# The operands of four layernorm sums staged by VectorE instead of ScalarE and GpSimd, in a two-layer sequence model

### What does this kernel compute?

```python
def _layernorm(x, axis=-1, eps=1e-5):
    m = jnp.mean(x, axis=axis, keepdims=True)
    v = jnp.var(x, axis=axis, keepdims=True)
    return (x - m) / jnp.sqrt(v + eps)
...
    # layer 0: a gated scan h_t = c_t*h_{t-1} + v_t over time, then out = layernorm(h)*gamma + beta + x
    x = x + _L0_attn_ref(_layernorm(x, axis=-1), ...)
    # MLP 1024 -> 4096 -> 1024 with weights rounded to 8 bits (fake quantization) and low-rank terms
    x = x + _L0_ffn_ref(_layernorm(x, axis=-1), ...)
    # layer 1: RWKV time mixing (two scans over time)
    x = x + _L1_attn_ref(_layernorm(x, axis=-1), ...)
    # three 1024 x 1024 products and a tanh
    x = x + _L1_ffn_ref(_layernorm(x, axis=-1), ...)
```

### Which lines change?

In `ln_stream_stats` the copy (ScalarE) and the square (GpSimd) of a tile become a copy and a square on VectorE, one after the other, and the matmuls wait for VectorE alone. The two calls of `ln_stats` with stage "sg" lose that argument and so take the other branch of the function, which stages one tile at a time on VectorE; the first layernorm has used that branch already.

```diff
                         at = tmax(slot_mm[si % 2], tok)
-                        k.dep(["scalar"], at=at or None)
-                        def cst(s, sb=sb, src=src):
-                            s.activation(sb[:, 0:512], src, AF.Copy)
-                            s.mark()
-                        k.S(cst)
-                        k.dep(["gpsimd"], at=at or None)
-                        def sqg(g, sb=sb, src=src):
-                            g.tensor_mul(sb[:, 512:1024], src, src)
-                            g.mark()
-                        k.G(sqg)
-                        k.dep(["tensor"], ["scalar", "gpsimd"])
+                        k.dep(["vector"], at=at or None)
+                        def cst(v, sb=sb, src=src):
+                            v.tensor_copy(sb[:, 0:512], src)
+                            v.tensor_mul(sb[:, 512:1024], src, src)
+                            v.mark()
+                        k.V(cst)
+                        k.dep(["tensor"], ["vector"])
...
         lnh_rows = ln_stats(lambda kk, n: HD[kk][:, n * NSZ:(n + 1) * NSZ],
-                            lambda kk, n: scan_done[kk], EX[0], EX[1],
-                            stage="sg")
+                            lambda kk, n: scan_done[kk], EX[0], EX[1])
...
         ln2_rows = ln_stats(lambda kk, n: Hr[kk][:, n * NSZ:(n + 1) * NSZ],
-                            lambda kk, n: comb_done[(kk, n)], EX[0], EX[1],
-                            stage="sg")
+                            lambda kk, n: comb_done[(kk, n)], EX[0], EX[1])
```

### What did one profiled run look like?

How to read it: one execution, slowest core, us unless ns; L and a number is a source line. 1 busy time by engine, 2 the same in 40 slices (tenths; PEclk the granted TensorE clock), 3 DMA queues, 4 the chain that set the end, 5 groups by cost and what they waited for, 6 DMA issues and landing times.

```text
span 3203.7 us, 23423 instructions; the slowest of 8 cores (3173.0 to 3203.7 us)
## 1 busy us (share of the span) xinstructions
PE 1409.4 (44%) x7364; PEld 722.1 (23%) x7364; DVE 1328.4 (41%) x1494; ACT 762.3 (24%) x984; POOL 343.2 (11%) x252
## 2 busy tenths in 40 slices
PE   3054432012023037878878771216506545230985
PEld 0021110000012025555555550002202211000332
DVE  3866652853899950000000000375484521015222
ACT  0033333013011003322332223404504410160002
POOL 0300013322300000000000002350040000132000
PEclk9987765555566568899889895558758877555997
DMA  7224420420233320000000027110010023823016
GB/s 171 79 79 120 123 86 0 122 75 0 32 109 106 105 70 18 27 27 21 11 24 27 27 37 152 59 53 0 1 39 0 1 62 99 154 93 105 1 28 170
DMA packets 86040, 201.15 MB, mean 63 GB/s; under 512 B 13424, under 2 KB 29808, under 8 KB 83104
## 3 DMA queue, kind: packets, MB, share of 16 engines
q1 hardware_dynamic: 69168, 165.77, 18.0%
q0 software_dynamic: 14736, 19.20, 4.1%
q10 hardware_dynamic: 2016, 14.68, 1.3%
HBM read 178.97 MB, written 39.85 MB: 68 GB/s over the span
## 4 chain that ended last, share of the span: by engine, by line
DVE 35%; PE 22%; DMA 19%; ACT 13%; issue 7%; POOL 1%; SPq 1%; DVEq 1%; ACTq 0%; POOLq 0%
PE PB L38 22%; DVE SC L38 12%; DVE X L38 9%; DMA E<-SP 7%; ACT L38 5%; DVE E L38 5%; DMA SC<-SP 5%; ACT SC L38 4%; DVE XB L38 3%; DVE H L38 3%; DMA AT<-SP 2%; ACT X L38 2%; DVE MX L38 2%; DVE AT L38 2%; DMA E<-WPRT 2%
## 5 line engine op out<-in xcount | busy, mean ns | idle before, releaser
L38 ACT ACT_TABLE_LOAD x270 | 346.4, 1283 | 2426.4 <-PE PB L38 1307.2
L38 PE MATMUL PB<-XB,X 128*128 128x256 bf16 (+1 forms) x2304 | 356.3, 304 | 316.8 <-DVE X L38 120.8
L38 PE MATMUL PB<-E,H 128*128 128x256 bf16 (+1 forms) x2176 | 288.6, 294 | 199.2 <-DVE H L38 136.4
L38 PE MATMUL PB<-XB,H 128*128 128x512 bf16 x896 | 229.7, 415 | 262.8 <-DVE X L38 156.3
L38 DVE TENSOR_SCALAR SC<-PB,QS,SMT 128x256 f32<-128x256 f32 x64 | 34.8, 544 | 713.4 <-PE PB L38 494.3
L38 PE MATMUL PB<-SC,ONESB 128*128 128x512 bf16 x320 | 156.9, 613 | 370.1 <-ACT SC L38 193.2
L38 PEld LDWEIGHTS PB<-XB,X 128*128 128x128 bf16 x2304 | 217.2, 103 | 417.9 <-issue 342.3
L38 PE MATMUL PB<-X,H 128*128 128x512 bf16 x512 | 145.2, 454 | 319.0 <-DVE ABACK L38 113.7
L38 PEld LDWEIGHTS PB<-E,H 128*128 128x128 bf16 x2176 | 215.3, 101 | 264.3 <-issue 230.4
L38 PEld LDWEIGHTS PB<-XB,H 128*128 128x128 bf16 x896 | 90.0, 105 | 402.8 <-issue 326.1
L38 DVE TENSOR_SCALAR E<-PB 128x512 f32<-128x512 f32 x40 | 24.4, 680 | 316.1 <-PE PB L38 316.1
(11 more groups left out here) (130 smaller groups left out, 1926.2 us busy)
## 6 DMA issues: line engine op xcount, KB each, us to landing
AT<-WFCT SPq DMA_DIRECT2D x32, 512.0 KB, 4.2
E<-WFCT SPq DMA_DIRECT2D x32, 512.0 KB, 4.7
AT<-WPRT SPq DMA_DIRECT2D x32, 512.0 KB, 3.3
E<-WPRT SPq DMA_DIRECT2D x32, 512.0 KB, 3.3
AT<-SP SPq DMA_DIRECT2D x32, 512.0 KB, 3.7
E<-SP SPq DMA_DIRECT2D x32, 512.0 KB, 3.7
E<-SP SPq DMA_DIRECT2D x56, 256.0 KB, 5.8
X<-XT SPq DMA_DIRECT2D x2, 4096.0 KB, 31.1
```

The source lines that it names most:

```text
L38: ins = f(*args, **kw)
```

### How long did it take before?

| | before |
|---|---|
| median of 3 runs (lowest to highest) | 3209.55 us (3205.71 to 3265.32) |
| the profiled execution: its time / its span | 3205.25 us / 3203.7 us |
| busy: TensorE matmul | 1409.4 us (44%) |
| busy: VectorE | 1328.4 us (41%) |
| busy: ScalarE | 762.3 us (24%), of it 270 table loads 346.4 us |
| busy: GpSimd | 343.2 us (11%) |
| chain that ended last | VectorE 35%, TensorE 22%, DMA 19%, ScalarE 13% |

### Faster or slower?

The edit saved 2.8% of the run time.

The changed kernel takes 3118.57 us (median of 10 runs, 3109.76 to 3128.79), the kernel before 3210.21 us in the same comparison (10 runs). The ratio is 0.9724, 95% interval 0.9706 to 0.9741: 2.8% faster. Single executions can be some per cent slower whatever the kernel, with a lower granted clock on one die (3246.01 us beside 3204.25 to 3213.61 for the kernel before, clock 0.69 beside 0.72); the ratios in this document leave such runs out, the medians do not.

The account below looks back on a forecast made before the run. The prediction took the staging loop of ScalarE, GpSimd and TensorE, with VectorE waiting, to bound the four passes. Savings of 25 + 33 + 25 = 83 us off 3209.55 gave about 3126 us, range 3110 to 3148.

Parts of the forecast that it names:

- The sum of the four passes: All four changed layernorm passes: 25 us after h, 33 before the MLP, 25 in both streamed ones, 83 us off.
- the pace of the first layernorm: First layernorm, already in the new form: a tile every 1.27 us; 32 tiles and a tail make 42 us.
- The turn of a ring slot: Streamed layernorms: a round falls from 9.07 to 7.5 us, 8 rounds saving 12.5 us for each pass.
- The strongest way to the other side: Streamed passes: loads land later than 3.74 us, giving nothing; kernel 3151 us; chance of ending within 2% 0.13.
- What the passes lose the kernel loses: After both resident waits: everything is VectorE's own work in program order, so the passes' saving reaches the kernel whole.
- hide behind: First layernorm: a tile's two matmuls of 1.01 us are hidden behind VectorE's staging at 1.27 us a tile.

### Why was the prediction right?

The forecast was 3126 us, in a range of 3110 to 3148; measured are 3118.57 us, where the kernel before took 3210.21.

**The main cause.** The four layernorm sums were paced by their staging and its hand-over to TensorE (the two streamed ones by their loads besides), with VectorE waiting: 295.7 us in all, of which 212.1 are left, and the 83.6 us between are the whole difference of the profiled spans (79.5 us on the mean core). The medians differ by 91.6 us; the profiled execution of the changed kernel was the slowest of its ten, and the 8 us beyond the four passes are not placed. What made the old passes long was how their loops were cut, not their engines: in the two resident passes two tiles at a time took both staging buffers, and in all four each ScalarE step began with a table load of 1.28 us. With the old engines kept but one tile at a time and one table load for each pass, the kernel took 3112.13 us, the same as the change within the intervals (ratio to the kernel before 0.9712, interval 0.9685 to 0.9739; the change 0.9724, interval 0.9706 to 0.9741). With VectorE staging in pairs the two resident stretches went back from 42.8 and 42.2 to 67.0 us each, and the kernel to 3190.74 us (ratio 0.994, interval 0.9907 to 0.9972).

**Both floors had to go.** In the layernorm before the MLP, where the old loop took 75.1 us, splitting the pairs alone left 67.9, dropping the table loads alone left 71.8, and both together left 43.9. The single savings of 7.2 and 3.3 us make 10.5 of the 31.2: each edit lays open the other floor at once. The streamed passes had no pairs, and there the one table load for each pass was enough (76.0 to 64.3 and 77.2 to 64.6 us).

**The sum of the four passes: right.** 25 + 33 + 25 = 83 us were forecast (the pass over h, the one before the MLP, and the two streamed ones), from VectorE's waits and the pace of the first layernorm, which already had the new form; measured are 24.6 + 32.9 + 26.1 = 83.6. The turn of a ring slot was to be 7.5 us and is 7.48 in the turn shown, in which two small misses cancel: the load takes 3.94 us where 3.74 were put, the staging and sums 3.54 where 3.75 were put. The strongest way to the other side, loads that come so much later when all cores ask faster that the streamed passes give nothing, did not happen: the median load into that slot went from 3.7 to 3.8 us.

**What the passes lose the kernel loses: right.** The reason given, that everything behind the sums is VectorE's own work in order, says too much: VectorE goes on with the mean and deviation and then waits for ScalarE's part of them (7.22 us after the layernorm of h), and later for loads. What the step needs is that the work behind the sums waits for them and moves up whole, and it did: the stretches between the passes kept their length within 2 us (157.0 to 156.2 and 1189.1 to 1187.5 us). About 8 us came back in the time mixing of the profiled execution (736.3 us before, 744.7 after), where VectorE waits for loads of the residual (VectorE's idle time before these additions: 169.7 us on core 3 before, 180.5 after). With the old engines in the better order the same stretch was 735.3 us, and with VectorE staging the resident passes in pairs and the streamed ones as in the change 737.9 us, though the streamed passes of both were as short; so the staging does not bring it, and what lengthened it in that one execution stays open.

**One step was wrong for the passes that changed, without harm to the number:** that the two matmuls "hide behind" VectorE's staging at 1.27 us a tile. In the first layernorm, where this was read, the chain of waits goes through the two in turn, so that neither hides (kernel before, 49 to 88 us, shares by engine and tile):

```profile
by line: PE PB L38 43.6%; DVE SC L38 37.2%; issue 17.8%; DVEq L115 2.2%
```

In the changed passes it is TensorE that sets the pace. The first fence is of the kernel before, 740 to 760 us, the second of the kernel after, 690 to 700 us, both before the MLP:

```profile
by line: PE PB L38 39.7%; ACT L38 26.2%; ACT SC L38 23.2%; issue 13.1%; ACTq L115 0.8%
```

```profile
by line: PE PB L38 86.5%; issue 19.6%
```

Before, the chain ran through the sums, the table loads (26.2%) and ScalarE's copies in turn; after, through TensorE alone. The timeline of the kernel after has its pace:

```profile
694.30 1.01 PE L38 MATMUL PB<-SC,ONESB 128*128 128x512 bf16 x2 [0.28 <-PE PB L38]
...
695.57 1.01 PE L38 MATMUL PB<-SC,ONESB 128*128 128x512 bf16 x2 [0.26 <-PE PB L38]
```

TensorE works 1.01 us, waits 0.26 us for its own end, and starts again: 1.27 us. This wait stands in the kernel: `K.body` lets every step of an engine begin with a wait for that engine's step before. VectorE alone would be quicker. At the start of the same pass, with both buffers free, it begins a tile 1.13 us after the one before:

```profile
666.85 0.43 DVE L38 CAST SC<-H 128x512 bf16<-128x512 f32 x1
...
667.98 0.43 DVE L38 CAST SC<-H 128x512 bf16<-128x512 f32 x1
```

That is why it hardly matters which engine stages once a tile's staging fits beside TensorE's 1.27 us, VectorE's 1.13 or GpSimd's square of 1.04 us. The estimate stood because the first layernorm ran at that same 1.27 us. Whether the sums would be quicker with many tiles in one step of TensorE was not tried.

**Table loads.** In this kernel ScalarE's Copy is reloaded whenever it stands in a new body, though nothing else ran on ScalarE in between: splitting 32 pairs into 64 bodies raised the loads from 270 to 302, merging them into 2 lowered them to 240. Merging also spares ScalarE the start of each step, 0.19 us of idle ahead of each load of 1.28 us where the pairs were split; the runs do not part the two. The Trainium skill, "ScalarE activation tables: per-element evaluation and per-set limits", section "Table sets in the compiler and the runtime", says that the compiler's back end places the table loads per block; the counts agree. The Trainium skill, "GPSIMD Engine Reference", section "Elementwise — side-by-side cycle accounting", has GpSimd 1.96 times slower than VectorE in an fp32 add of two tensors of 2048 columns; here, for squares of 512 columns written as bf16, it is 1.04 to 0.68 us, 1.5 times, and as the run with the old engines shows, it costs nothing here.

### What carries over to other kernels?

Before moving work to a faster engine, look at what the slow loop waits for: buffers that two tiles take at once, and a table load in front of every ScalarE step, can cost more than the engine's own speed: here the old engines, ordered otherwise, took 3112.13 us and the faster one 3118.57. Floors hide each other, so an edit that removes one of two may show 3 of 31 us; test the two together before dropping either. A pass elsewhere in the same kernel that already has the new form gives the price of the change, and the chain of waits, not who is busy beside whom, tells which engine sets that price, and whether it is the same one in both passes.

### What did the runs show of the hardware that was not expected?

VectorE's operations took longer while GpSimd worked on two SBUF inputs. Timeline of the kernel before, after the layernorm of h, VectorE's rows and then GpSimd's:

```profile
569.40 1.56 DVE L38 TENSOR_TENSOR SC<-SC,E 128x512 f32<-128x512 f32 x1
571.08 1.29 DVE L38 TENSOR_SCALAR SC<-SC,SMT 128x512 f32<-128x512 f32 x1
...
574.86 0.69 DVE L38 TENSOR_TENSOR SC<-SC,E 128x512 f32<-128x512 f32 x1
575.66 0.55 DVE L38 TENSOR_SCALAR SC<-SC,SMT 128x512 f32<-128x512 f32 x1
```

```profile
568.64 1.78 POOL L38 TENSOR_TENSOR SC<-H,E 128x512 f32<-128x512 f32 x1 [34.19 <-ACT E L38]
570.56 1.52 POOL L38 TENSOR_TENSOR SC<-SC,E 128x512 f32<-128x512 f32 x1
```

The same VectorE multiplication takes 0.69 us alone and 1.56 us beside GpSimd's, and the scaling behind it, with one SBUF tensor as input, 0.55 and 1.29 us. The Trainium skill, "SBUF — State Buffer", section "SBUF: two separate sides", says that the two engines take turns, an instruction at a time, on a pair of SBUF ports that VectorE's operations need in a two-port mode or with two SBUF inputs; these rows agree as far as they go. No run here shows in which mode the scaling ran, or takes GpSimd's work away to test the cause. A split with VectorE's copies beside GpSimd's squares was not tried.

The sums' matmuls did not run faster where the granted clock was higher. Busy time of the engines in two stretches of the kernel after, the first layernorm's sums and those before the MLP (stretch, us, PE, PEld, DVE, ACT and POOL busy us with counts, granted clock, DMA share, GB/s), and under it a row of the timeline in the first:

```profile
47.00:88.00 41.00, 31.54 (x63) 4.37 (x64) 32.27 (x63) 0.00 (x0) 0.00 (x0) 1.00 0.36 60
667.00:709.00 42.00, 31.13 (x62) 4.37 (x64) 32.69 (x64) 0.00 (x0) 0.00 (x0) 0.50 0.05 23
```

```profile
61.87 1.01 PE L38 MATMUL PB<-SC,ONESB 128*128 128x512 bf16 x2 [0.26 <-DVE SC L38]
```

A tile's two matmuls take 1.01 us at a granted clock of 1.00 (2.4 GHz) and 1.01 us at 0.50 (1.2 GHz; the rows at 694.30 and 695.57). So the pace of the first layernorm could be carried over to stretches with half the granted clock; had the sums been slower there, the estimate from it would have been too short. Why the higher level gave nothing here was not looked into.
